# Narrow expert items with the rows stationary, turned one unit later

## The chip, the cores and the metric

The kernel runs on one core of a Trainium2 chip. Its time is device time in microseconds (us), from one launch; lower is better. The engines of the core are TensorE (PE, with its weight loads PEld), VectorE (DVE), ScalarE (ACT), GpSimd (POOL) and SyncE (SP), which issues most of the transfers.

## What is computed

625 nodes with 512 features pass through four layers, each added to its input: a relational graph layer, a two-level mixture of experts, a second graph layer, and a mixture of eight experts in which each node takes two. The change touches only the last:

```python
logits = jnp.einsum('btd,ed->bte', h, w_r) + b_r
topk_vals, topk_idx = jax.lax.top_k(logits, K)            # K = 2 of 8
gates = jax.nn.softmax(topk_vals, axis=-1)
hid = jax.nn.gelu(jnp.einsum('nd,edf->nef', hf, W1) + b1, approximate=False)   # 512 -> 2048
expert_stack = jnp.einsum('nef,efd->ned', hid, W2) + b2                        # 2048 -> 512
...
mixed = jnp.sum(gathered * gates_flat[:, :, None], axis=1).reshape(B, T, d)
return x + mixed
```

The kernel computes an expert only for the nodes that chose it, 1250 rows in all.

## The kernel before

**Items.** The rows of an expert are cut into items of up to 256 slots. A node's row is scattered by POOL to a DRAM buffer, `xg_rows`, at its slot; the first item's rows are picked by matmuls instead (`pick`). For these inputs there are nine items. An item is narrow if it holds at most 128 rows and wide otherwise; in the order of the experts they are N W N W N W W W N. PE reads this from `items` and takes one of two bodies by an If: a narrow one leaves out the second half of the second layer.

**Units.** Each item has 16 units, in `ORDER`: h0 h1 h2 o0 h3 o1 h4 o2 h5 o3 h6 o4 h7 o5 o6 o7. h(q) is 256 of the 2048 hidden columns (first layer), o(q) the same 256 as inputs of the second layer. A unit's weights are 128x1024 f32, 512 KB. SP loads them in pairs; ACT rounds them to a high part (`hi_item`), and the low part is what is left, by POOL for even units and DVE for odd ones. Each product takes three matmuls, high by high, high by low and low by high (`three`). `split_slot` holds eight units, so unit m + 8 is rounded after PE has used unit m.

**First layer.** The weights stand in the array and the rows (`XC`, 256 slots) stream, two halves of 128 hidden columns: 2 x 4 x 3 = 24 matmuls of 256 columns, in narrow items as well. What comes out has hidden columns on partitions. ACT adds the bias and takes the gelu in the bank, and DVE makes the two halves `HD` of it, which stand in the array for the second layer: 12 matmuls of 512 columns, or 6 in a narrow item. After h7 PE transposes the next item's rows (`gather`), and ACT and DVE split them.

**What sets the order.** Each engine runs its own program, in order, and waits on counters: PE on `even_lo` and `odd_lo` (weights), `hd_lo` (hidden halves) and `xc_lo` (rows); ACT on `h_full`, `o_used` and landings; DVE on `gelu_done` and `item_hi`. ACT's program in a unit is: wait for PE's unit, gelu if it is an h, then `hi_item(i, m + DEEP)`. At the end of an item ACT copies the two halves of the output and stores 256 rows.

**Ahead of the items** DVE computes from the counts the first slot of each expert, each row's slot, the picks, and the list of items. PE waits for `first_ready` to learn whether item 0 is wide, and branches.

## Time and profile before

| | us |
|---|---|
| median of three runs | 1036.05 |
| lowest and highest | 1033.78, 1039.02 |
| the profiled execution | 1032.37 |
| its span, first to last instruction | 1030.5 |
| PE busy in it | 912.1 |
| DVE, ACT, POOL busy | 731.2, 450.5, 310.7 |

Durations below are from the one profiled execution, counted from the first instruction. Matmul rows overlap: of 24 matmuls in a row of 2.98 us the last one's end is modelled, so a unit's time is read from start to start. "idle before" is the time for which the engine stood still ahead of a row, with the work that released it.

### The profile page before, as it was taken

How to read it: one execution, taken by the hardware profiler on the slowest of the kernel's cores; microseconds unless marked ns; L12 is line 12 of the kernel's file. 1: busy time of each engine (PE TensorE's matmuls, PEld its weight loads, DVE VectorE, ACT ScalarE, POOL GpSimd, SP SyncE). 2: the span in 40 equal slices, each digit the busy share in tenths (PEclk: the TensorE clock that was granted, in tenths of full speed). 3: DMA queues.
4: the chain of work that ended last, by engine and by line, in shares of the span. 5: the costliest groups of instructions: out<-in, count | busy, mean ns of one | idle time of the engine just before them, and what ended most of it. 6: DMA issues, size and time to landing. Idle time of an engine off the chain costs nothing.

```text
span 1030.5 us, 17303 instructions
## 1 busy us (share of the span) xinstructions
PE 912.1 (89%) x5713; PEld 799.7 (78%) x5714; DVE 731.2 (71%) x1381; ACT 450.5 (44%) x785; POOL 310.7 (30%) x152
## 2 busy tenths in 40 slices
PE   2998998999887998998998858999999999999970
PEld 2876887888666887777878648998999999999960
DVE  7895977766486787897576988865855954555683
ACT  3232755544123343214231145756665665564650
POOL 4243000100000356212111015544644543444453
PEclk9999999999989999999999979999999999999985
DMA  7221100100295422111201108865775775656634
GB/s 249 82 64 60 41 0 1 42 1 1 66 407 201 142 91 64 60 42 60 85 1 62 62 19 292 302 233 187 262 264 197 253 256 191 216 187 221 222 127 146
DMA packets 47229, 140.58 MB, mean 136 GB/s; under 512 B 6577, under 2 KB 6958, under 8 KB 46926
## 3 DMA queue, kind: packets, MB, share of 16 engines
q1 hardware_dynamic: 36930, 124.69, 34.4%
q10 hardware_dynamic: 5772, 10.12, 2.9%
q0 software_dynamic: 4480, 5.14, 1.9%
q8 instruction: 29, 0.48, 0.2%
q14 instruction: 18, 0.15, 0.0%
HBM read 118.18 MB, written 21.75 MB: 136 GB/s over the span
## 4 chain that ended last, share of the span: by engine, by line
PE 63%; DVE 17%; issue 7%; POOL 6%; ACT 2%; DMA 2%; DVEq 1%; ACTq 0%; POOLq 0%; SPq 0%
PE bank L770 52%; PE bank L876 7%; DVE stats L1135 2%; POOL wsp L435 2%; POOL BIG L435 2%; DVE BIG L1128 2%; POOL BIG L467 1%; DVE X L1711 1%; DVE XT L1128 1%; DVE HB L1598 1%; DMA BIG<-og_rows,slot 1%; POOL HB L443 1%; DVE X L1601 1%; PE bank L1048 1%; DMA X<-in_x 1%
## 5 line engine op out<-in xcount | busy, mean ns | idle before, releaser
L770 PE MATMUL bank<-BIG 128*128 128x256 f32 (+4 forms) x1443 | 246.0, 329 | 1.2 <-DVE HB L1665 1.2
L770 PEld LDWEIGHTS bank<-BIG 128*128 128x128 f32 (+2 forms) x1443 | 216.8, 189 | 25.1 <-DVE HB L1665 1.4
L431 POOL TENSOR_TENSOR wsp<-raw,wsp 128x1024 fp32r<-128x1024 f32 x36 | 89.5, 2504 | 434.2 <-ACT wsp L482 434.2
L770 PE MATMUL bank<-wsp,BIG 128*125 128x512 f32 (+1 forms) x612 | 150.7, 395 | 5.1 <-DVE BIG L1128 3.4
L770 PEld LDWEIGHTS bank<-BIG,wsp 128*128 128x128 f32 x1080 | 132.0, 190 | 6.6 <-issue 3.1
L770 PE MATMUL bank<-BIG,wsp 128*128 128x256 f32 x1080 | 132.9, 281 | 3.9 <-DVE wsp L1128 2.9
L770 PEld LDWEIGHTS bank<-wsp,BIG 128*125 128x125 f32 (+1 forms) x612 | 111.9, 186 | 31.4 <-issue 4.6
L482 ACT ACTIVATE wsp<-raw 128x1024 fp32r<-128x1024 f32 x112 | 115.0, 1057 | 44.4 <-PE bank L770 39.0
L770 PE MATMUL bank<-wsp,XT 128*125 128x512 f32 x480 | 117.2, 404 | 3.6 <-DVE XT L1128 2.0
L435 POOL TENSOR_TENSOR wsp<-raw,wsp 128x1024 fp32r<-128x1024 f32 x36 | 86.7, 2409 | 108.2 <-ACT wsp L482 108.2
L770 PEld LDWEIGHTS bank<-wsp,XT 128*125 128x125 f32 x480 | 90.3, 190 | 27.4 <-DVE XT L1128 2.8
L876 PE MATMUL bank<-U,Z 125*125 125x189 f16 (+1 forms) x980 | 85.7, 250 | 16.0 <-DVE U L1426 12.5
L876 PEld LDWEIGHTS bank<-U,Z 125*125 125x125 f16 x980 | 83.5, 139 | 18.5 <-DVE U L1426 14.1
L1421 DVE TENSOR_SCALAR Z<-Z 125x626 f16<-125x626 f16 x196 | 74.0, 402 | 29.5 <-PE bank L876 25.3
L730 ACT ACTIVATE bank<-bank,b1e 128x256 f32<-128x256 f32 x144 | 58.4, 444 | 81.5 <-PE bank L770 81.2
L1128 DVE TENSOR_TENSOR wsp<-raw,wsp 128x1024 fp32r<-128x1024 f32 x40 | 72.2, 1810 | 24.4 <-ACT wsp L482 24.4
L1893 DVE CAST BIG<-bank 128x512 fp32r<-128x512 f32 x72 | 49.4, 686 | 46.6 <-ACT bank L730 46.4
L1128 DVE TENSOR_TENSOR BIG<-U,BIG 125x512 fp32r<-125x512 f32 (+1 forms) x45 | 52.8, 1183 | 41.4 <-ACT BIG L482 41.4
L482 ACT ACTIVATE BIG<-U 128x1024 fp32r<-128x1024 f32 (+1 forms) x64 | 55.7, 884 | 45.5 <-DVE U L1324 32.3
L1128 DVE TENSOR_TENSOR BIG<-bank,BIG 128x512 fp32r<-128x512 f32 (+2 forms) x107 | 70.0, 665 | 5.0 <-ACT BIG L482 2.3
L482 ACT ACTIVATE BIG<-HB 128x1024 fp32r<-128x1024 f32 (+2 forms) x54 | 47.2, 885 | 48.7 <-DVE HB L1665 36.5
L770 PE MATMUL bank<-XT,wsp 128*128 128x314 f32 (+1 forms) x384 | 59.7, 317 | 7.1 <-DVEq L1539 7.1
(254 smaller groups left out, 1109.4 us busy)
## 6 DMA issues: line engine op xcount, KB each, us to landing
raw<-in_wmoe SPq DMA_DIRECT2D x38, 1024.0 KB, 4.9
U<-in_wmoe SPq DMA_DIRECT2D x19, 1024.0 KB, 4.8
raw<-in_wstat SPq DMA_DIRECT2D x36, 512.0 KB, 3.4
HB<-in_wmoe SPq DMA_DIRECT2D x18, 1024.0 KB, 4.8
xg_rows<-BIG SPq DMA_DIRECT2D x1, 6656.0 KB, 23.5
og_rows<-BIG SPq DMA_DIRECT2D x1, 6144.0 KB, 39.1
BIG<-gate_rows ACTq DMA_DIRECT2D x32, 156.5 KB, 3.2
Z<-xg_rows SPq DMA_DIRECT2D x9, 512.0 KB, 5.5
```

Source lines behind the costliest of these rows:

```text
L431: pool.tensor_tensor(low, raw[:, slot, :], hi.bitcast(F32), ALU.subtract).then_inc(weight_lo, 1)
L435: pool.tensor_tensor(split_slot(k, 1), raw_slot(k), split_slot(k, 0).bitcast(F32), ALU.subtract).then_inc((even_lo, odd_lo)[k % 2], 1)
L443: pool.tensor_tensor(HB[0:TP, j, :], HB[0:TP, j, :], rows[:, 2 + g, :], ALU.mult).then_inc(weighed, 1)
L467: pool.indirect_dma_start(GO[:, c, j, :], None, og_rows, bass.IndirectOffsetOnAxis(ap=slot[:, j, c:c + 1], axis=0)).then_inc(go_in[j], 16)
L482: act.activation(dst, src, ACT.Copy).then_inc(sem_, 1)
L730: ins = act.activation(b, b, ACT.Gelu, bias=b1e[:, bass.ds(e * 16 + (2 * q + f), 1)])
L770: last = pe.matmul(o_, l, r, start=start and n == 0 and m == 0, stop=stop and n == len(terms) - 1 and m == 2)
L876: last = pe.matmul(ps[j][0:TP, 0:CW].rearrange("p (r n) -> p r n", r=NR)[:, :, d0:d0 + dw], ohs[:, u, TP * j:TP * j + TP], ohk[:, u, 0:NR ...
L1128: ins = dve.tensor_tensor(dst, src, hi.bitcast(F32), ALU.subtract)
L1135: did(dve.bn_stats(stats[:, j, :], src[0:TP, j, :]))
L1421: source = dve.tensor_scalar(ohs[:, u, 0:NP2], iok[:, 0:NP2], es[:, bass.ds(it * UNR + u, 1)], None, ALU.is_equal)
L1893: dve.tensor_copy(HD[:, q % 3, 0, :, :], b).then_inc(hd_hi, 1)
```

## The change

In narrow items the rows now stand in the array and the weights stream, 256 columns: 4 x 3 = 12 matmuls a first-layer unit. What comes out has slots on partitions. ACT copies it to SBUF (`rows_copied`), PE transposes its two halves back into the first half of the same bank (`h_turned`), and then the gelu and DVE's halves follow, on 128 columns in place of 256. `TURN` says behind which unit PE turns which: h0 behind h1, h1 behind h2, h2 behind h3 and so on, h6 behind h7 and h7 behind o5. On ACT the high part of unit m + 8 stands between the copy and the gelu, but ahead of the first three units' gelus the other way round.

The items are put into another order, so that If and Else are not needed inside a loop: item 0 as it was (the first expert's, narrow if short), then all wide ones, then the narrow ones. Here that is N W W W W W N N N. ACT and DVE get three loops, PE a first item in an If and two loops. DVE's arithmetic for slots and for the list of items is written anew. A narrow item stores 128 rows.

```diff
+TURN = {1: 0, 2: 1, 4: 2, 6: 3, 8: 4, 10: 5, 12: 6, 13: 7}
+        def turned_rows(q):
+            return ps[2 + q % 4][:, 0:256].rearrange("p (a n) -> p a n", a=2)
+        def plain_rows(q):
+            return rows_all[:, q % 3, 0:256].rearrange("p (a n) -> p a n", a=2)
...
 # ScalarE
+            n_wide = act.value_load(items[0:1, NI + 2:NI + 3], min_val=1, max_val=NI)
+            short_first = act.value_load(first_narrow, min_val=0, max_val=1)
+            def narrow_item(i):
                 e = act.value_load(items[0:1, bass.ds(i, 1)], min_val=0, max_val=NX - 1)
                 for m, (kind, q) in enumerate(ORDER):
                     if kind == "h":
                         act.wait_ge(h_full, i * 8 + (q + 1))
+                        copy(plain_rows(q), ps[2 + q % 4][:, 256:512].rearrange("p (a n) -> p a n", a=2), rows_copied)
+                    else:
+                        act.wait_ge(o_used, i * 8 + (q + 1))
+                    if m == PER_ITEM - 1:
...
+                        copy(ysf[:, 0, :], ps[0][:, :], ys_done)
+                    if m > 2:
+                        hi_item(i, m + DEEP)
+                    if m in TURN:
+                        act.wait_ge(h_turned, i * 8 + (TURN[m] + 1))
+                        gelu(i, e, TURN[m], 128)
+                    if m <= 2:
+                        hi_item(i, m + DEEP)
+                    if (kind, q) == ("h", 7):
+                        gathered(i * 2 + 2)
+                store_rows(i, 1)
+            with act.Fori(0, short_first) as i:
+                narrow_item(i)
+            with act.Fori(short_first, n_wide) as i:
...
+            with act.Fori(n_wide, n_items) as i:
+                narrow_item(i)
 # TensorE
+            def narrow_item(i):
+                pe.wait_ge(xc_lo, i * 2 + 2)
+                for m, (kind, q) in enumerate(ORDER):
+                    wh, wl = unit(i, m)
+                    if kind == "h":
+                        three(ps[2 + q % 4][:, 256:512],
+                              [(XC[:, 0, kc, 0:128], XC[:, 1, kc, 0:128], wh[:, kc, :], wl[:, kc, :])
+                               for kc in range(KD)], True, True).then_inc(h_full, 1)
+                        if q == 7:
+                            gather(i * 16 + 16)
+                    else:
+                        second(i, q, wh, wl, 1)
+                    if m in TURN:
+                        t = TURN[m]
+                        pe.wait_ge(rows_copied, i * 8 + (t + 1))
+                        for f in range(2):
+                            last = pe.transpose(turned_rows(t)[:, f, :], plain_rows(t)[:, f, :], ident[:, :])
+                        last.then_inc(h_turned, 1)
-            with pe.If(first > 0):
+            with pe.If(short_first > 0):
                 pick()
-                item(0, 2)
+                narrow_item(0)
             with pe.Else():
                 pick()
-                item(0, 1)
+                wide_item(0)
...
-            with pe.Fori(1, n_items) as i:
-                wide = pe.value_load(items[0:1, bass.ds(i + (NI + 2), 1)], min_val=0, max_val=1)
-                with pe.If(wide > 0):
-                    item(i, 2)
-                with pe.Else():
-                    item(i, 1)
+            n_wide = pe.value_load(items[0:1, NI + 2:NI + 3], min_val=1, max_val=NI)
+            with pe.Fori(1, n_wide) as i:
+                wide_item(i)
+            with pe.Fori(n_wide, n_items) as i:
+                narrow_item(i)
 # VectorE, after the counts (one line of the new arithmetic)
+            dve.tensor_copy(first_narrow, short[0:1, :]).then_inc(first_ready, 1)
...
+                for m, (kind, q) in enumerate(ORDER):
+                    if m in TURN:
+                        hidden_halves(i, TURN[m], turned_rows(TURN[m]), 128)
+                    if m % 2:
+                        odd_low(i, m)
```

**The order on PE, inside the loop over narrow items.** `three` is a MATMUL row of L770 before and of L819 in the changed kernel; `bank` is a PSUM bank, `BIG` holds `XC`, `HD` and half of the weights, `wsp` the other half, `rows` the copied rows. Before, from h2 to h5:

```order
L770 MATMUL bank<-BIG,wsp 128x256 x24
L1084 REGISTER_ALU
L770 MATMUL bank<-wsp,BIG 128x512 x6
L1069 REGISTER_ALU
L770 MATMUL bank<-BIG 128x256 x24
L770 MATMUL bank<-BIG 128x512 x6
```

and of the changed kernel:

```order
L819 MATMUL bank<-wsp,BIG 128x256 x12
L1167 MATMUL bank<-ident,rows 128x128 x2
L1124 REGISTER_ALU
L819 MATMUL bank<-wsp,BIG 128x512 x6
L1116 REGISTER_ALU
L819 MATMUL bank<-BIG 128x256 x12
L1167 MATMUL bank<-ident,rows 128x128 x2
L819 MATMUL bank<-BIG 128x512 x6
```

Each first-layer unit has half the matmuls, and two transposes of the unit before it stand behind.

**The order on PE, at the end of item 0.** Before, the taken body is the Else one, and the loads for the loop follow it at once:

```order
L1061 MATMUL bank<-ident,Z 128x128 x8
L770 MATMUL bank<-BIG 128x512 x18
L1095 UNCONDITIONAL_BRANCH
L1099 TENSOR_LOAD items
L1099 ISA x2
L1100 UNCONDITIONAL_BRANCH
```

and of the changed kernel:

```order
L1110 MATMUL bank<-ident,Z 128x128 x8
L1167 MATMUL bank<-ident,rows 128x128 x2
L819 MATMUL bank<-BIG 128x512 x6
L1167 MATMUL bank<-ident,rows 128x128 x2
L819 MATMUL bank<-BIG 128x512 x12
L1170 UNCONDITIONAL_BRANCH
L1097 MATMUL bank<-BIG 128x256 x40
...
L819 MATMUL bank<-BIG 128x512 x36
L1173 UNCONDITIONAL_BRANCH
L1177 TENSOR_LOAD items
```

The taken body is now the If one, and L1170 leaps over the whole Else body, the second `pick` and a wide item.

**The order on ACT, where item 0 begins.** L482 (L491 in the changed kernel) is `copy`, L730 (L735) the gelu. Before:

```order
L482 ACTIVATE BIG<-U 128x1024 x2
L722 TENSOR_LOAD items
...
L724 TENSOR_LOAD items
L724 ISA x2
L727 ISA
L730 ISA
L730 ACT_TABLE_LOAD
L730 ACTIVATE bank<-bank,b1e 128x256
```

and of the changed kernel:

```order
L491 ACTIVATE BIG<-U 128x1024 x2
L744 TENSOR_LOAD items
L744 ISA x2
L745 TENSOR_LOAD items
L745 ISA x2
L746 TENSOR_LOAD spans
L746 ISA x2
L772 UNCONDITIONAL_BRANCH
L750 TENSOR_LOAD items
L750 ISA x2
L491 ACT_TABLE_LOAD
L491 ACTIVATE rows<-bank 128x256
L491 ACTIVATE wsp<-raw 128x1024
L491 ACTIVATE rows<-bank 128x256
L735 ISA
L735 ACT_TABLE_LOAD
L735 ACTIVATE bank<-bank,b1e 128x128
```

Two more registers are loaded, the first high part of a weight stands ahead of the first gelu, and there are two table loads. The bodies of the other two loops have none; before, the one above was inside the loop over all items.

## Rows read from the trace of the kernel before

**Rows 1.** The page: the chain that ended last, shares of the span by line
```profile
PE bank L770 52%; PE bank L876 7%; DVE stats L1135 2%; POOL wsp L435 2%; POOL BIG L435 2%; DVE BIG L1128 2%; POOL BIG L467 1%; DVE X L1711 1%; DVE XT L1128 1%; DVE HB L1598 1%; DMA BIG<-og_rows,slot 1%; POOL HB L443 1%; DVE X L1601 1%; PE bank L1048 1%; DMA X<-in_x 1%
```

**Rows 2.** Windows, items 0, 2, 3, 8: length; busy PE, PEld, DVE, ACT, POOL; clock; DMA
```profile
625.40:662.60 37.20, 36.60 (x249) 34.29 (x250) 34.76 (x34) 25.92 (x37) 20.47 (x9) 0.95 0.90 321
...
708.40:743.90 35.50, 34.86 (x249) 32.81 (x250) 28.29 (x26) 24.93 (x37) 17.43 (x8) 1.00 0.69 239
743.90:789.60 45.70, 45.70 (x298) 41.62 (x297) 25.17 (x27) 25.91 (x37) 21.17 (x9) 1.00 0.63 224
...
961.50:996.30 34.80, 34.80 (x249) 32.40 (x247) 28.40 (x26) 25.09 (x37) 17.95 (x9) 1.00 0.55 199
```

**Rows 3.** Timeline, narrow item 4: start, length, engine, line, out<-in, count, [idle before, releaser]
```profile
810.80 1.56 PE L770 MATMUL bank<-wsp,BIG 128*128 128x512 f32 x6
...
812.21 2.98 PE L770 MATMUL bank<-BIG,wsp 128*128 128x256 f32 x24
...
812.97 2.42 POOL L435 TENSOR_TENSOR wsp<-raw,wsp 128x1024 fp32r<-128x1024 f32 x1 [1.80 <-ACT wsp L482]
813.87 2.60 DVE L1128 TENSOR_TENSOR wsp<-raw,wsp 128x1024 fp32r<-128x1024 f32 x1 [0.30 <-ACT wsp L482]
...
815.03 1.57 PE L770 MATMUL bank<-wsp,BIG 128*128 128x512 f32 x6
815.33 0.81 ACT L730 ACTIVATE bank<-bank,b1e 128x256 f32<-128x256 f32 x2 [1.49 <-PE bank L770]
816.06 2.00 ACT L482 ACTIVATE wsp<-raw 128x1024 fp32r<-128x1024 f32 x2
...
819.30 1.03 PE L1061 MATMUL bank<-ident,Z 128*128 128x128 f32 x8
...
820.10 4.36 PE L770 MATMUL bank<-BIG 128*128 128x512 f32 x18
...
823.35 1.62 DVE L1128 TENSOR_TENSOR BIG<-HB,BIG 128x1024 fp32r<-128x1024 f32 x1
...
824.34 2.90 POOL L435 TENSOR_TENSOR BIG<-U,BIG 128x1024 fp32r<-128x1024 f32 x1 [0.46 <-ACT BIG L482]
```

**Rows 4.** Lines 714 and 1863: copies and subtractions of 256 columns, ns min/median/max
```profile
L714 ACT ACTIVATE BIG<-bank x4: 378/388/405, 622.0 to 622.9; 128x256 fp32r<-128x256 f32 x4
...
L1863 DVE TENSOR_TENSOR BIG<-bank,BIG x4: 411/412/424, 622.7 to 623.7; 128x256 fp32r<-128x256 f32 x4
```

**Rows 5.** Timeline, PE and ACT, where item 0 begins
```profile
625.43 10.25 PE L770 MATMUL bank<-BIG,wsp 128*128 128x256 f32 x72 [2.95 <-DVE wsp L1128]
...
630.30 1.28 ACT L730 ACT_TABLE_LOAD   x1
...
635.60 1.06 ACT L482 ACTIVATE wsp<-raw 128x1024 fp32r<-128x1024 f32 x1 [3.19 <-DMA raw<-in_wmoe]
...
636.24 0.94 PE L770 MATMUL bank<-wsp,BIG 128*128 128x512 f32 x3 [0.57 <-issue]
```

**Rows 6.** Windows with the granted clock (PEclk), ahead of and in item 0
```profile
588.00:592.00 4.00, 2.60 (x13) 2.08 (x14) 3.86 (x7) 0.71 (x3) 0.00 (x0) 1.00 0.00 0
626.00:628.00 2.00, 2.00 (x15) 2.00 (x14) 2.00 (x3) 0.67 (x1) 1.70 (x2) 0.69 0.81 205
628.00:630.00 2.00, 2.00 (x11) 2.00 (x11) 2.00 (x3) 2.00 (x3) 0.62 (x1) 0.50 0.87 188
```

**Rows 7.** Lines 1092, 1102, 1099: branches and a load of PE's sequencer, ns min/median/max
```profile
L1092 PEldq COMPARE_BRANCH  x1: 3419/3419/3419, 611.9 to 611.9; - x1
...
L1102 PEldq COMPARE_BRANCH  x13: 87/169/3323, 662.1 to 958.8; - x13
...
L1099 PEldq TENSOR_LOAD <-items x1: 303/303/303, 660.4 to 660.4; - x1
```

**Rows 8.** Timeline, DVE, first operation of the slots' arithmetic
```profile
609.70 0.16 DVE L1790 TENSOR_SCALAR cum<-bank 128x8 f32<-128x8 f32 x1
```

**Rows 9.** Timeline, ACT, the second output copy of the last item
```profile
996.92 0.59 ACT L482 ACTIVATE Z<-bank 128x512 f32<-128x512 f32 x1
```

162 lines of the change are left out of this document (98 added, 64 removed).

## The prediction

> **What bounds the kernel now.** I read the chain of work that ended last first: line 770, the three-pass matmuls of TensorE (PE), holds 52% of the span [rows 1]. Then a table of windows, one for each of the nine items of the expert stage, 625.4 to 996.3 us. In eight of them PE is busy for all but 0.6 us at most; four are narrow (0, 2, 4, 8), five wide; the rows show 35.5 for item 2 and 34.8 for item 8 (item 4 too), and 45.7 for a wide one [rows 2]. The stage is 371 of the 1030.5 us of the span, and PE sets it; only item 0 is something else: it has 0.90 of the DMA engines' time and ends 2 us late. So the change must be read as: what does PE save in the narrow items, and which engine is late next. For that I took the timeline of one narrow item, all engines [rows 3].
>
> One narrow pair is a first-layer unit of 24 matmuls (812.21 to 815.03: 2.82 us, 0.1175 each) and a second-layer unit of 6 (810.80 to 812.21: 1.41). Eight pairs and the 0.80 us gather (819.30 to 820.10) make 34.6, the window's 34.8.
>
> **What the change does, part by part.**
>
> *First-layer units of narrow items.* 12 matmuls of 256 columns in place of 24 of the same shape: 12 x 0.1175 = 1.41, saves 1.41 a unit. Two turns are added; the nearest row has eight 128x128 transposes in 0.80 us [rows 3], so 0.20 a unit. PE alone would need 8 x (1.41 + 0.20 + 1.41) + 0.80 = 25.0 us an item, against (35.5 + 34.8 + 34.8) / 3 = 35.03 in items 2, 4 and 8. That is the lower bound of an item.
>
> The Trainium skill has a rule against this part ("TensorE: Matmul & The Clock Gate", Part 4): a transposing matmul takes about 275 ns inside a kernel and doesn't count as activity for the clock. By it a turn would cost 0.55 and three items 8 us more; the gather's row speaks for 0.10 a transpose, and the sum goes by that.
>
> *The round trip of a pair.* T is the moment at which PE turns from h(q+1) to the next instruction. ACT starts 0.30 after the matmul row that follows a first-layer unit (815.03 and 815.33 [rows 3]); I take 0.40, from that row's weight load on. ACT copies (0.39, the 256-column row of [rows 4]), makes a high part (1.06; two in 2.01, so 0.95 to the next start) and runs two 128-column gelus: a pair of 256-column ones is 0.81 [rows 3], and I take 0.60. So gelu(q) is done at T + 2.35. DVE's two halves are 0.41 each by the nearest 256-column row [rows 4]: hidden rows ready at T + 3.25. PE wants them after turn, o(q-1), h(q+2), turn: T + 3.22. So the turn one step later just hides the trip; a pair is 3.02 to 3.07.
>
> *The lock between DVE and GpSimd.* This is the next bound. POOL subtracts an even unit in 2.42, DVE an odd one. DVE's row started at 813.87 and took 2.60 while POOL ran until 815.39: 1.52 of waiting and 1.08 of work. The other way round POOL started 824.34 during DVE's row that ended 824.97, and took 2.90: it ended 2.27 after DVE [rows 3]. They exclude each other, so a pair costs at least 2.27 + 1.08 = 3.35, and 2.42 + 1.08 = 3.5 if neither waits at the door. Before, the pair of 4.23 covered this; now it doesn't. I take 3.4 a pair in the middle of an item.
>
> *Both ends of an item, which have no unit in front to hide the trip.* With E the end of h7: gather to E + 0.80, turn 6, o5 to 2.41, turn 7 to 2.61. ACT reaches gelu(6) at 2.30, then copies the gathered rows (two of 0.60), and gelu(7) ends 4.85. So o6 starts at 3.27 (PE waits 0.7) and o7 at 5.85 (waits 1.2), ending 7.26. ACT empties the bank, issues the store and is ready at 10.5: copy(0) is done at 10.9, turn 0 waits 0.8 for it and o0 another 0.9: o0 starts at 13.7. From o0 five second-layer and five first-layer units (14.1) and four turns (0.8) follow, and from the third pair on the lock's 3.4 stands for 3.02, 0.37 each, 1.1: the next E is at 29.7. **A narrow item is 29.7 us**: 25.0, 3.6 at the ends, 1.1 from the lock. Three of them save 3 x (35.03 - 29.7) = **16.0**. Their transfers would be 9.2 MB in 29.7 us, 310 GB/s: item 0 had 321 [rows 2], so DMA allows it. Low parts are made eight units ahead, so landings have time.
>
> *The table loads.* The order shows none in the wide and the last loop (before: one an item), and two in item 0. That takes 1.28 us of ACT from items 1 to 8, off the path in wide ones; my ends above are already without it.
>
> *Item 0.* It is narrow, but its weights aren't there. ACT's part of units 8 and 9 waits for a landing until 635.60 [rows 5]. Before, gelu(0) ran ahead of that wait, behind the table load, at 631.6, and PE had 24-matmul units to bridge it, so o0 started at 636.24, waiting 0.57. Now h0 and h1 are over by 629; copy(0) comes after a table load and two more register loads (I guess 635), and hi(8), queued in front of gelu(0), blocks ACT: hi(8) to 636.6, copy(1) 637.0, table 638.3, gelu(0) 638.9, halves 639.8. o0 starts at 639.9, 3.7 later. From there 20.3 us of matmuls, gather and turns, 1.9 for the two waits before o6 and o7, about 1 from the lock, and a slow clock. For that: PE sat 2.95 us idle before 625.43, and the granted clock was 0.69 and 0.50 in 626 to 630, and full soon after [rows 5, 6]: 0.62 + 1.0, about 1.7 us lost. I add 2. End of o7 at 665.1 instead of 662.6.
>
> *The jump.* Item 0 now is the body behind If, and PE must leap over the Else body. Such leaps have rows: the one to the Else body took 3.42 us, and L1102, thirteen times, 0.17 in the middle but 3.32 once [rows 7]; I take this for the first leap over a body, behind the first wide item, since item 2 behind it is 0.7 longer than item 8 [rows 2]. Two register loads of 0.30 with their checks (0.65 each) and the loop's head follow, some 2.1 with the rest. PE's sequencer gets past the last wait of item 0 only 0.07 before o7 starts, so item 1 starts 3.4 + 2.1 - 1.5 = 4.0 after o7 ends; before, 0. PE idle for 4 us costs the clock again, 1.8. So item 0 and the passage lose 2.5 + 4.0 + 1.8 = **8.3**. That first leap with its 0.7 goes, and is in the 35.03; the 3.42 one goes too, since the branch now falls through.
>
> *The slots' arithmetic on DVE.* 18 small operations stand where 9 were up to the slots, in 11 steps for 7. An operation takes 0.16 [rows 8], with what follows it some 0.2 a step and 0.1 for one beside it: about +1.5 for the slots. It hides: PE was in its branch until 615.3 (611.9 + 3.4 [rows 7]), and what PE needs for the picks comes 1.5 later, at 615.0. PE starts at 615.0, **-0.4**. Uncovered it would cost 1.5. The item list is shorter by about 0.9, so weights leave some 0.6 later, behind POOL's row scatter.
>
> *The tail.* The second copy of the last item (0.59, half of it beside the first) is gone [rows 9] and the store is half as large: **-0.9**, between 0.5 and 1.3.
>
> Sum: -16.0 + 8.3 - 0.4 - 0.9 = **-9.0 us** on a span of 1030.5. The profiled execution took 1032.4 in all, 1.9 around the span, and lies below the median of the runs (1036.05, from 1033.8 to 1039.0). I carry the difference over to the median: 1036.05 - 9.0 = **1027.0**. Between bounds: items at 28.4 (no lock) to 31.5 make -20 to -10.5; item 0 and the passage +4 to +11; with the rest, -17 to -1.
>
> **Rivals.**
>
> *The leap is cheap.* [...] If this leap costs the 0.17 of the median row, item 1 starts 0.9 after o7, too short for the clock to fall: 3.2 + 1.8 come back, 1022. Against it: both rows of a first leap.
>
> *The lock doesn't bite and the ends are short.* DVE and POOL fall into step, ACT keeps up: items of 28, -5 more, 1022 too, or less.
>
> *Slower: the hidden rows land behind a locked low part.* DVE works in order: halves(q), then the odd low part. If ACT reaches gelu(q) just after DVE has begun a blocked low part, the halves wait up to 2.6 - 0.9 = 1.7 (I take 1.3), PE waits for them, and this holds in each pair, since the phase is the same. A pair then is 3.4 + 1.3 = 4.7, an item 29.7 + 5 x 1.3 = 36.2, and three of them 3.5 longer than before; with 8.3 - 1.3 it is +10.5, 1046. It decides at a pair of 3.4 + (32.7 - 29.7) / 5 = 4.0, where an item of 32.7 only pays for item 0. For it: the slack of the trip is nil. Against: POOL starts at T + 1.85, DVE's part then ends at T + 5.3, before the next gelu at T + 3.4 + 2.35.
>
> *Washed out.* Idle at the ends (3.6 of 8 us) pulls the clock down in each narrow item, 1.7 each, and item 0 loses 2 more: -2, 1034. A stretch of 4 us with 2.60 busy kept the full clock [rows 6], so this is less likely.
>
> *It doesn't do what it says* would be an order that still has 24 matmuls a unit; the order has 12.
>
> **How the numbers follow.** Forecast 1027 (1022.5 to 1031) 0.48; cheap leap 0.12; no lock 0.10; washed out 0.17; slower 0.13. About 0.5% (5.2 us) is what a measurement of this kernel can tell from no change. Faster by more: 0.12 + 0.10 + 0.46 = 0.68; within: 0.19; slower: 0.13. The range takes in the fast rivals and most of the wash: 1018 to 1037.
>
> **What would show each step.** Narrow items 6 to 8 of 29.7, with first-layer units of 1.41 and PE waiting for DVE's halves; DVE's odd parts at 2.6 and the sum of POOL and DVE parts near 3.4 a pair; in item 0 a PE gap from 629 to 635, o0 near 640; a branch of 3.3 on PE at its end and 4 us of gap; wide items at 45.7. I'm wrong if a pair is over 4, if the clock falls in items 6 to 8, or if item 1 starts with no gap.

## The result, and the profile after

| | before | after |
|---|---|---|
| median of the four runs beside each other | 1034.91 | 1020.92 |
| lowest and highest | 1031.8, 1039.02 | 1019.33, 1022.87 |
| the profiled execution | 1032.37 | 1020.81 |
| its span | 1030.5 | 1018.7 |

The ratio is 0.9863, with a 95% interval of 0.9823 to 0.9903: 14 us faster. The forecast was 1027.0, with 1018 to 1037 around it. The two profiled spans differ by 11.8.

The page of the changed kernel, the chain that ended last, by line:

```profile
PE bank L819 49%; PE bank L925 7%; DVE BIG L1205 3%; DVE stats L1212 2%; DVE wsp L1205 2%; POOL wsp L444 1%; POOL BIG L444 1%; POOL BIG L476 1%; DVE X L1788 1%; DVE XT L1205 1%; DVE HB L1675 1%; DMA BIG<-og_rows,slot 1%; POOL HB L452 1%; DVE X L1678 1%; PE bank L1097 1%
```

The three-pass matmuls hold 49% in place of 52% [rows 1], and DVE's low parts and halves (L1205, "DVE BIG" and "DVE wsp") are now on the chain with 5%, against 2% for the same line (L1128) on BIG.

The windows answer to [rows 2]. The columns are the same; the items are 0, 1 (wide), 6 and 8 (narrow), each up to the start of the next:

```profile
625.43:668.06 42.63, 30.57 (x168) 26.32 (x169) 30.97 (x35) 29.66 (x48) 27.82 (x11) 0.84 0.90 322
668.06:715.39 47.33, 47.33 (x296) 43.26 (x297) 22.61 (x25) 22.72 (x33) 18.22 (x8) 0.96 0.50 181
...
898.23:927.37 29.14, 26.44 (x169) 22.91 (x168) 23.95 (x26) 24.58 (x44) 22.47 (x9) 1.00 0.85 307
...
956.32:985.18 28.86, 26.41 (x169) 22.71 (x167) 23.98 (x26) 24.09 (x43) 23.28 (x9) 1.00 0.68 248
```

A narrow item takes 29.0 us (29.14, 28.95 and 28.86) where it took 35.03, and PE is idle in 2.5 to 2.7 of them, by these rows. The granted clock stays full in all three. Item 0 is 5.4 longer than before. The wide item behind it is 1.6 longer than the other wide ones (45.70 to 45.73, at a clock of 1.00); its own clock is 0.96.

For the sum I count from a fixed point ahead of the stage, the first matmul that counts the slots. It starts at 607.75 before and at 608.07 after, and the program ahead of it is the same. From there to the end it was 422.75 and is 410.6:

| from the counting matmul, us | forecast | measured |
|---|---|---|
| narrow items 6 to 8 | -16.0 | 3 x 35.03 to 86.95: **-18.1** |
| item 0, passage and slow item 1 | +8.3 | (42.63 - 37.2) + (47.33 - 45.7): **+7.1** |
| start of h0 | -0.4 | 17.36 for 17.68: **-0.3** |
| tail | -0.9 | 33.5 for 34.2: **-0.7** |
| sum | -9.0 | **-12.1** |

**Inside a narrow item.** The timeline of item 6 (start, length, engine, line, tiles, count, [idle before, releaser]); it answers to [rows 3]:

```profile
900.60 1.23 DVE L1205 TENSOR_TENSOR BIG<-U,BIG 128x1024 fp32r<-128x1024 f32 x1 [5.27 <-ACT BIG L491]
...
901.69 0.44 PE L1167 MATMUL bank<-ident,rows 128*128 128x128 f32 x2 [0.45 <-ACT rows L491]
...
904.50 1.66 PE L819 MATMUL bank<-wsp,BIG 128*128 128x512 f32 x6 [0.77 <-DVE BIG L1205]
...
907.57 3.06 PE L819 MATMUL bank<-BIG 128*128 128x512 f32 x18
...
910.60 1.63 PE L819 MATMUL bank<-BIG 128*128 128x512 f32 x6
...
912.08 3.17 POOL L444 TENSOR_TENSOR BIG<-U,BIG 128x1024 fp32r<-128x1024 f32 x1 [0.18 <-ACT BIG L491]
...
913.45 0.38 PE L1167 MATMUL bank<-ident,rows 128*128 128x128 f32 x2
...
913.69 2.63 DVE L1205 TENSOR_TENSOR BIG<-U,BIG 128x1024 fp32r<-128x1024 f32 x1
...
913.92 3.01 PE L819 MATMUL bank<-wsp,BIG 128*128 128x512 f32 x18
...
914.88 0.59 ACT L735 ACTIVATE bank<-bank,b1e 128x128 f32<-128x128 f32 x2
...
916.25 0.41 DVE L1973 CAST BIG<-bank 128x256 fp32r<-128x256 f32 x1
...
917.26 1.64 PE L819 MATMUL bank<-wsp,BIG 128*128 128x512 f32 x6
...
920.17 1.03 PE L1110 MATMUL bank<-ident,Z 128*128 128x128 f32 x8
...
922.65 0.38 PE L1167 MATMUL bank<-ident,rows 128*128 128x128 f32 x2
...
923.93 1.61 PE L819 MATMUL bank<-BIG 128*128 128x512 f32 x6 [0.91 <-DVE BIG L1205]
```

From o0 to o1 and o2 a pair takes 3.07 and 3.03, then 3.32 and 3.34 (910.60 to 913.92 to 917.26). A turn costs 0.14 where PE doesn't wait behind it; in front of o3 it is 0.47 from turn to matmul, 0.33 of it a wait. The rows say for what. POOL's part of 912.08 ends at 915.25, and DVE's, begun at 913.69, at 916.32: DVE waits 1.56 for POOL and works 1.07, as in the rows of before. Where POOL is idle the same subtraction takes 1.23 in all (900.60). The gelu is done at 915.47, but DVE's halves (L1973) start only at 916.25.

**Item 0.** PE and ACT in the changed kernel, where [rows 5] shows before:

```profile
630.20 1.28 ACT L491 ACT_TABLE_LOAD   x1 [0.33 <-issue]
631.50 0.38 ACT L491 ACTIVATE rows<-bank 128x256 f32<-128x256 f32 x1
634.58 1.06 ACT L491 ACTIVATE wsp<-raw 128x1024 fp32r<-128x1024 f32 x1 [2.70 <-DMA raw<-in_wmoe]
...
635.93 1.28 ACT L735 ACT_TABLE_LOAD   x1
637.22 0.60 ACT L735 ACTIVATE bank<-bank,b1e 128x128 f32<-128x128 f32 x2
...
631.93 0.69 PE L1167 MATMUL bank<-ident,rows 128*128 128x128 f32 x2 [3.53 <-ACT rows L491]
...
638.84 1.62 PE L819 MATMUL bank<-wsp,BIG 128*128 128x512 f32 x3 [2.19 <-issue]
```

The order of events is the forecast one: the landing of unit 8's weights (634.58) stands ahead of the first gelu, and o0 starts at 638.84, 4.26 later. It is only unit 8's high part that stands there. In the code of narrow items the gelu of h0 comes ahead of the high part of unit 9, and the gelu of h1 ahead of that of unit 10; from unit 11 on the high part comes first.

**The leap.** The branch L1170, ns min/median/max of its two executions, and PE at item 1:

```profile
L1170 PEldq COMPARE_BRANCH  x2: 83/2096/4108, 611.6 to 662.2; - x2
...
668.06 4.11 PE L819 MATMUL bank<-BIG,wsp 128*128 128x256 f32 x20 [4.29 <-issue]
```

The branch took 0.083 where it fell through and 4.11 where it leapt over the Else body. PE stood still for 4.29. For 4 us after it the granted clock was 0.58: most of that time at the lower of the two levels, 1.2 GHz, and full (2.4 GHz) behind it:

```profile
668.06:672.06 4.00, 4.00 (x21) 4.00 (x22) 0.00 (x0) 0.00 (x0) 0.00 (x0) 0.58 0.81 314
```

### The profile page after: what moved, and what is told of

It is laid out like the page before. It is cut to its first block, busy times and chain, and to the rows that moved or that the text cites. A ratio compares the mean times of both kernels' runs of the same rounds, so it can differ in the third digit from the quotient of the medians.

```text
span 1018.7 us, 16642 instructions
## 1 busy us (share of the span) xinstructions
PE 883.0 (87%) x5393; PEld 764.6 (75%) x5393; DVE 708.7 (70%) x1388; ACT 443.4 (44%) x806; POOL 324.7 (32%) x152
## 4 chain that ended last, share of the span: by engine, by line
PE 60%; DVE 21%; issue 6%; POOL 4%; ACT 3%; DMA 2%; DVEq 1%; ACTq 1%; POOLq 0%; SPq 0%
PE bank L819 49%; PE bank L925 7%; DVE BIG L1205 3%; DVE stats L1212 2%; DVE wsp L1205 2%; POOL wsp L444 1%; POOL BIG L444 1%; POOL BIG L476 1%; DVE X L1788 1%; DVE XT L1205 1%; DVE HB L1675 1%; DMA BIG<-og_rows,slot 1%; POOL HB L452 1%; DVE X L1678 1%; PE bank L1097 1%
## 5 line engine op out<-in xcount | busy, mean ns | idle before, releaser
L819 PE MATMUL bank<-BIG 128*128 128x256 f32 (+4 forms) x1299 | 233.7, 337 | 6.2 <-DVE BIG L1205 5.0
L440 POOL TENSOR_TENSOR wsp<-raw,wsp 128x1024 fp32r<-128x1024 f32 x36 | 89.6, 2509 | 434.4 <-ACT wsp L491 434.4
L819 PEld LDWEIGHTS bank<-BIG 128*128 128x128 f32 (+2 forms) x1299 | 200.6, 190 | 32.1 <-issue 7.5
L819 PE MATMUL bank<-wsp,BIG 128*125 128x512 f32 (+2 forms) x852 | 184.2, 368 | 12.5 <-DVE BIG L1205 5.7
L819 PEld LDWEIGHTS bank<-wsp,BIG 128*128 128x128 f32 (+1 forms) x852 | 143.5, 190 | 42.3 <-issue 14.3
L491 ACT ACTIVATE wsp<-raw 128x1024 fp32r<-128x1024 f32 x112 | 116.5, 1057 | 46.4 <-PE bank L819 40.2
L444 POOL TENSOR_TENSOR wsp<-raw,wsp 128x1024 fp32r<-128x1024 f32 x36 | 93.7, 2607 | 91.4 <-ACT wsp L491 91.3
L819 PE MATMUL bank<-wsp,XT 128*125 128x512 f32 x480 | 117.1, 404 | 3.6 <-DVE XT L1205 2.0
L819 PEld LDWEIGHTS bank<-wsp,XT 128*125 128x125 f32 x480 | 90.3, 190 | 27.5 <-DVE XT L1205 2.8
L1205 DVE TENSOR_TENSOR wsp<-raw,wsp 128x1024 fp32r<-128x1024 f32 x40 | 69.8, 1751 | 26.5 <-ACT wsp L491 26.2
L735 ACT ACTIVATE bank<-bank,b1e 128x256 f32<-128x256 f32 (+1 forms) x144 | 51.7, 401 | 68.4 <-PE bank L819 68.4
L1205 DVE TENSOR_TENSOR BIG<-U,BIG 125x512 fp32r<-125x512 f32 (+1 forms) x45 | 51.2, 1147 | 43.1 <-ACT BIG L491 43.0
L1973 DVE CAST BIG<-bank 128x512 fp32r<-128x512 f32 (+1 forms) x72 | 40.9, 568 | 55.8 <-ACT bank L735 55.7
L819 PEld LDWEIGHTS bank<-BIG,wsp 128*128 128x128 f32 x600 | 74.2, 191 | 5.9 <-issue 4.7
L819 PE MATMUL bank<-BIG,wsp 128*128 128x256 f32 x600 | 74.7, 283 | 4.3 <-issue 4.3
L491 ACT ACTIVATE BIG<-U 128x1024 fp32r<-128x1024 f32 (+1 forms) x64 | 56.1, 884 | 49.3 <-DVE U L1401 32.2
L491 ACT ACTIVATE BIG<-HB 128x1024 fp32r<-128x1024 f32 (+2 forms) x54 | 47.6, 885 | 48.3 <-DVE HB L1742 36.6
L819 PE MATMUL bank<-XT,wsp 128*128 128x314 f32 (+1 forms) x384 | 59.7, 317 | 7.2 <-DVEq L1616 7.2
L1205 DVE TENSOR_TENSOR BIG<-bank,BIG 128x512 fp32r<-128x512 f32 (+3 forms) x107 | 61.5, 585 | 5.0 <-ACT BIG L491 2.3
```

The lines of the kernel that those rows point to most:

```text
L440: pool.tensor_tensor(low, raw[:, slot, :], hi.bitcast(F32), ALU.subtract).then_inc(weight_lo, 1)
L444: pool.tensor_tensor(split_slot(k, 1), raw_slot(k), split_slot(k, 0).bitcast(F32), ALU.subtract).then_inc((even_lo, odd_lo)[k % 2], 1)
L491: act.activation(dst, src, ACT.Copy).then_inc(sem_, 1)
L735: ins = act.activation(b, b, ACT.Gelu, bias=b1e[:, bass.ds(e * 16 + (2 * q + f), 1)])
L819: last = pe.matmul(o_, l, r, start=start and n == 0 and m == 0, stop=stop and n == len(terms) - 1 and m == 2)
L1205: ins = dve.tensor_tensor(dst, src, hi.bitcast(F32), ALU.subtract)
```

## The experiments

"Item 0" below is from the start of its h0 to the start of item 1, and "from the count" is the time from the first counting matmul to the end. In the changed kernel these are 42.63 and 410.6.

### 1. The other body behind the branch

```diff
-            with pe.If(short_first > 0):
+            with pe.If(short_first < 1):
                 pick()
-                narrow_item(0)
+                wide_item(0)
             with pe.Else():
                 pick()
-                wide_item(0)
+                narrow_item(0)
```

> The changed kernel with the two bodies of item 0 swapped: If holds the wide one, Else the narrow one that runs, so that PE leaps ahead of the picks and not behind item 0. My theory, the leap costs time where nothing covers it: the 3.4 us leap stands again at 612 us, where PE waits for DVE anyway (picks at 615.5, 0.2 later), and behind item 0 the loop's loads follow at once. The gap of 4.3 us between items 0 and 1 goes, and item 1 (47.3 us in the changed kernel) is 45.7 again, since the clock doesn't fall: 4.3 + 1.6 - 0.2 = 5.7 us less than the changed kernel, a span near 1013.0, and 17 less than the kernel before. Rival, the gap is the register loads and the loop's entry, and the leap is a by-row: 2 us of gap stay and item 1 stays at 47: 1016 to 1018.

Measured: 405.5 from the count, 5.2 less; 0.9843 [0.9805, 0.9881] of before. The leap and item 1's start:

```profile
L1170 PEldq COMPARE_BRANCH  x1: 3400/3400/3400, 615.9 to 615.9; - x1
...
670.13 2.03 PE L819 MATMUL bank<-BIG,wsp 128*128 128x256 f32 x15 [0.23 <-issue]
```

The leap moved ahead of the picks, where DVE's arithmetic covers it; the gap shrank to 0.23 and item 1 to 45.83. Gap and clock together are 4.1 + 1.5 = 5.6 us, against 5.8 in the forecast, and they repeat: in experiments 7 to 10, which have this edit too, item 1 follows without a gap and takes 45.7 to 45.8. The rest doesn't come out at nothing piece by piece, only in the sum: o7 of item 0 ends 1.9 later, counted alike, since the weights of unit 8 landed 1.9 later (28.4 from the count, for 26.5), and h0, the narrow items and the tail are 0.7, 0.4 and 1.0 shorter. Experiment 10 says how much of that is one execution against another. The median, 1020.17, isn't to be told from the changed kernel's 1020.92: for this edit alone the 5.2 stands in one trace, not in the times.

### 2. No low parts on DVE in narrow items

```diff
-                        odd_low(i, m)
+                        dve.wait_ge(item_hi, i * PER_ITEM + (m + DEEP + 1))
+                        dve.nop().then_inc(odd_lo, 1)
```

> The changed kernel, but in narrow items DVE leaves out the low parts of the odd units (its counter goes on, the low part in the slot is an old one), so that nothing on DVE excludes POOL's subtraction. My theory of the lock: in the changed kernel three of the five middle pairs of a narrow item take 3.3 us in place of 3.03, and they go to 3.03; o0, o6 and o7 wait for gelus, not for the lock, and keep their waits (0.77, 0.90, 0.36): a narrow item of 28.1 in place of 28.95, with item 0 some 3 us less than the changed kernel in all, a span near 1015.5. Rival, the long pairs come from ACT's queue (copy, high part, gelu in turn): nothing changes, 1018 to 1019. Rival, DVE is what the ends wait for too: the waits before o6 and o7 go as well, 4 x 1.2 more, near 1011.

Measured: 408.5 from the count, 2.1 less where some 3 were expected; 0.985 [0.9817, 0.9884] of before, with a median of 1020.87 that is the changed kernel's. Narrow items take 28.2, 27.9 and 27.8 in place of 29.1, 28.95 and 28.9. Its PE rows in item 6, from o0:

```profile
909.02 1.67 PE L819 MATMUL bank<-wsp,BIG 128*128 128x512 f32 x6 [0.74 <-DVEq L1993]
...
912.09 3.06 PE L819 MATMUL bank<-BIG 128*128 128x512 f32 x18
...
915.12 1.63 PE L819 MATMUL bank<-BIG 128*128 128x512 f32 x6
...
918.11 3.03 PE L819 MATMUL bank<-wsp,BIG 128*128 128x512 f32 x18
```

Each pair is 2.99 to 3.07 now, the forecast 3.02 to 3.07. DVE's odd low parts are worth about 1.0 an item, 0.7 of it in the pairs (o0 to the gather is 15.0 for 15.7). This run takes away the wait for POOL and DVE's own work together; that most of it is the wait is read from the rows of item 6, 2.63 beside POOL and 1.23 without it. The ends didn't keep their waits as expected: o6 waits 0.22 for 0.91 and o7 0.83 for 0.37. The items' 3.0 don't show in full because item 0 is 44.6 here, with a leap of 6.26.

### 3. The turn at once, behind its own unit

```diff
-TURN = {1: 0, 2: 1, 4: 2, 6: 3, 8: 4, 10: 5, 12: 6, 13: 7}
+TURN = {0: 0, 1: 1, 2: 2, 4: 3, 6: 4, 8: 5, 10: 6, 12: 7}
```

> The changed kernel with each unit's rows turned right behind their own first-layer unit, not one unit later. My theory, the step later is what hides the trip through ACT: PE now stands after each first-layer unit for ACT's start and copy, 0.3 + 0.39 and a little, some 0.8 us, eight times an item. The gelus come earlier, so the waits before o6 and o7 (1.25 together) and at o0 go, and the lock's 0.9 hides in the longer pairs: 8 x 0.8 - 1.25 - 0.8 - 0.9 = 3.5 more an item, 32.4 in place of 28.95; over three items +10, item 0 about the same: a span near 1029, about as the kernel before. Rival, the reorder window of PE or a quick ACT hides it: 0.3 a unit or less, and the ends gain: 1017 or below.

Measured: 419.8 from the count, narrow items 31.5; 0.9986 [0.9967, 1.0005] of before, so nearly the whole gain is gone. PE in item 8:

```profile
975.46 0.44 PE L1167 MATMUL bank<-ident,rows 128*128 128x128 f32 x2 [0.47 <-ACT rows L491]
...
979.18 0.44 PE L1167 MATMUL bank<-ident,rows 128*128 128x128 f32 x2 [0.47 <-ACT rows L491]
```

PE waits for ACT's copy at each turn, and a pair takes 3.72. Turning one unit later is worth 2.5 an item.

### 4. The order of the items alone

The first-layer units, the copies and the turns of the kernel before stand in the loops of the changed one:

```diff
-                        three(ps[2 + q % 4][:, 256:512],
-                              [(XC[:, 0, kc, 0:128], XC[:, 1, kc, 0:128], wh[:, kc, :], wl[:, kc, :])
+                        for f in range(2):
+                            last = three(halves(2 + q % 4)[:, f, :],
+                                         [(wh[:, kc, 128 * f:128 * f + 128], wl[:, kc, 128 * f:128 * f + 128],
...
-                    if m in TURN:
...
```

> The changed kernel's order of items, loops and slots, with the old computation in narrow items (24 matmuls a first-layer unit, no turning, gelu and halves on 256 columns). It isolates the order. My theory: item 0 as before, then a leap of about 4.1 us, of which the sequencer's lead of 2.2 covers a part: 4.1 + 2.1 - 2.2 = 4.0 of gap, 1.6 of slow clock; the 0.7 in item 2 goes, the tail gains 0.5 to 0.8: +4 on the kernel before, a span near 1034.5. The narrow computation alone then is worth about 16 us against this one. Rival, the order is neutral or good by itself (no table loads, no If): 1029 to 1030, and the gain of the change is smaller than its narrow items show.

Measured: 428.4 from the count, 5.6 more than before; 1.0067 [1.0045, 1.0089] of it. Item 0 to the start of item 1 is 43.7, item 1 is 47.9, and narrow items are the old 34.7. PE at o0 and at item 1:

```profile
643.00 1.64 PE L813 MATMUL bank<-wsp,BIG 128*128 128x512 f32 x6 [2.03 <-issue]
...
674.44 1.86 PE L813 MATMUL bank<-BIG,wsp 128*128 128x256 f32 x7 [4.97 <-issue]
```

So the new order costs 5.6: item 0 and item 1 lose 6.5 and 2.2, and some 3 come back at h0, in the narrow items and in the tail. The rows stationary bring 5.6 + 12.1 = 17.7, nearly all of it in the narrow items (34.7 to 29.0, three times). Item 0 is slower here than before though its units are the old ones: the gelu of h0 stands behind ACT's four register loads (3.3 us), DVE makes its halves behind three of its own, o0 waits 2.03 for them, and the leap stands behind the item.

### 5. The last two turns one unit earlier

```diff
-TURN = {1: 0, 2: 1, 4: 2, 6: 3, 8: 4, 10: 5, 12: 6, 13: 7}
+TURN = {1: 0, 2: 1, 4: 2, 6: 3, 8: 4, 10: 5, 11: 6, 12: 7}
```

> In the changed kernel PE waits 0.91 us before o6 and 0.37 before o7 in each narrow item, since turn 6 stands behind h7 and turn 7 behind o5, with no first-layer unit in front of them. Here turn 6 stands behind o4 and turn 7 behind h7, one unit earlier each. If these waits are the round trip of the copy, the turn and the gelu, both go: a narrow item takes 29.0 - 1.25 = 27.7 us, the four of them give back 5.0, and the stage ends 5 us earlier than in the changed kernel: 405.6 us from the first row that counts the slots to the end, in place of 410.6. Against it: turn 6 behind o4 needs copy(6), which ACT can do only 0.4 after h6's matmuls; o4 (1.41) hides that. The rival: PE then waits the same time at the other side of the item, before turn 0, since ACT and DVE, not PE, set the length of the end (ACT there has seven copies and gelus, two copies of rows and one of the output): an item stays at 28.7 or more, and less than 1.5 us in all is won.

Measured: 403.6 from the count (expected 405.6), narrow items 27.3, 26.8 and 26.7 (expected 27.7); 1017.98 us, 0.9824 [0.9784, 0.9865]. PE at the end of item 8, from the gather on:

```profile
975.20 1.04 PE L1110 MATMUL bank<-ident,Z 128*128 128x128 f32 x8
...
976.21 4.34 PE L819 MATMUL bank<-BIG 128*128 128x512 f32 x18
```

o5, o6 and o7 run in one piece, and nothing new appears ahead of turn 0: the rival falls. The gain is larger than the "idle before" of 0.91 and 0.37. That column counts from the modelled end of the matmul before. From start to start, turn 7 to o6 was 1.28 where 0.14 does, and o6 to o7 (923.93 + 1.61 + 0.38) was 1.99 where 1.41 does: 1.14 + 0.58 = 1.7. In items 7 and 8 the wait ahead of turn 0 (0.37 and 0.27 in the changed kernel) is gone as well.

### 6. The gelus ahead of the landings, in all narrow items

```diff
-                    if m <= 2:
-                        hi_item(i, m + DEEP)
+                    if m == 2:
+                        for k in range(3):
+                            hi_item(i, k + DEEP)
```

> In item 0 of the changed kernel the first gelu waits behind the high part of unit 8, whose weights land only 26.5 us after the first row that counts the slots; so o0 starts at +30.8. Here, in narrow items, the high parts of units 8, 9 and 10 all stand behind the gelu of h1. Then the landing holds up no gelu: gelu(0) can follow copy(0), turn 0 at about +23.9 and the table load, at about +26; o0 starts at +27.5, 3.3 us earlier. But the weights of the units 8 to 10 are then the next bound: their high parts are needed for h5, eight units later, some 14 us after o0, so they don't bind. Expected: item 0 is 39.5 in place of 42.6, and the leap behind it starts as much earlier. In narrow items 6 to 8 o0 waits 0.77 in the changed kernel, part of it for the high part of unit 8 (1.06) in front of gelu(0): this goes, -0.5 an item. In all -4.5 us, 406 from the first counting row to the end. The rival: what delays item 0 is the transfers (0.90 of the DMA engines' time), which PE meets some units later: then PE waits later in item 0 by what o0 gained, and item 0 stays over 42.

A miss: 420.0 from the count, 9.4 more than the changed kernel, with item 0 at 43.9 and narrow items at 31.6 to 32.3; 0.9976 [0.995, 1.0002] of before. Item 8:

```profile
971.28 0.60 ACT L735 ACTIVATE bank<-bank,b1e 128x128 f32<-128x128 f32 x2
...
971.80 3.90 ACT L491 ACTIVATE wsp<-raw 128x1024 fp32r<-128x1024 f32 x4
...
973.84 2.58 DVE L1206 TENSOR_TENSOR wsp<-raw,wsp 128x1024 fp32r<-128x1024 f32 x1 [2.67 <-ACT wsp L491]
...
975.59 0.38 ACT L491 ACTIVATE rows<-bank 128x256 f32<-128x256 f32 x1
...
976.34 0.41 DVE L1974 CAST BIG<-bank 128x256 fp32r<-128x256 f32 x1
...
977.35 3.04 PE L820 MATMUL bank<-BIG 128*128 128x512 f32 x18 [2.63 <-DVE BIG L1206]
```

I had looked at which matmuls need the high parts, and not at what stands behind them. The wait of 2.63 at o1 is for DVE's halves of h1. Their gelu is done at 971.88, but in DVE's program the low part of unit 9 comes first; that waits for its high part, begins at 973.84, runs against POOL, and the halves start only at 976.34. Four high parts in one piece on ACT also hold up the copy of h3's rows (975.59) and the gelu of h2. The low parts then come late, and DVE and POOL run against each other through the whole item: from o1 (977.35) on every pair is 3.31 to 3.34. o0 itself waits 0.26 in place of 0.77, which is what I had expected.

### 7. Experiments 1, 5 and 6 together

> Three edits together: the body that item 0 takes stands behind the branch (no leap behind it; -5.2 us by its own run), the turns of h6 and h7 one unit earlier, and the gelus of h0 and h1 ahead of the high parts of units 8 and 9. If the three lie in different places they add up: -5.2 - 5.0 - 4.5 = -14.7 on the changed kernel's 410.6, that is 396 us from the first counting row to the end, and a median near 1006. If the end of a narrow item is set by ACT and DVE, the first term alone stays and the median is near 1014.

Measured: 406.1 from the count, against 396 expected; 0.9815 [0.9774, 0.9856]. Narrow items are 30.0, 3.2 longer than in experiment 5: that is experiment 6's price. Item 0 is 37.5, the shortest so far; of the 5.1 that it gained against the changed kernel 4.3 is the gap behind it. The median is 1018.29, against 1006 expected.

### 8. The same, with the gelus first in item 0 alone

```diff
-                    if m == 2:
+                    if m == 2 and start:
                         for k in range(3):
                             hi_item(i, k + DEEP)
+                    if m <= 2 and not start:
+                        hi_item(i, m + DEEP)
```

> The three edits together, with one difference: the high parts of units 8 to 10 stand behind the gelu of h1 in item 0 alone; in narrow items 6 to 8 they stand where the changed kernel has them. In the run of the three edits item 0 took 37.5 us and the narrow items 30.0 each, against 26.7 in the run with the turns earlier alone. If the 3.3 us an item come from the late high parts (POOL's and DVE's low parts then start later and alternate through the whole item), they go in items 6 to 8 and the gain in item 0 stays: 406.1 - 3 x 3.2 = 396.4 us from the first counting row to the end, a median near 1008. If the narrow items stay at 30, the edits disturb each other in another way. If item 0 is 41 again, the late high parts were not what shortened it.

Measured: 396.4 from the count, as expected; 1010.52 us, 0.9763 [0.9735, 0.9791] of before. So the narrow items' 3.2 came from the late high parts. Items 1 and 7:

```profile
665.01:710.85 45.84, 45.84 (x298) 41.77 (x297) 25.64 (x27) 24.25 (x35) 21.15 (x9) 1.00 0.66 230
...
921.00:947.80 26.80, 25.91 (x170) 23.03 (x170) 24.47 (x27) 24.07 (x43) 23.91 (x9) 1.00 0.95 341
```

Item 1 follows item 0 with no gap and at a full clock, and the narrow items take 26.8 and 26.7. The version is 14 us from the count below the changed kernel. In item 7 the DMA engines are at 0.95, so the transfers leave PE little room there; no run tests that.

### 9. Register loads of ACT moved away from item 0

```diff
+            act.wait_ge(first_ready, 1)
+            short_first = act.value_load(first_narrow, min_val=0, max_val=1)
             for b in range(2):
                 act.wait_ge(xt_full, b + 1)
...
-            n_items = act.value_load(items[0:1, NI + 1:NI + 2], min_val=1, max_val=NI)
-            n_wide = act.value_load(items[0:1, NI + 2:NI + 3], min_val=1, max_val=NI)
-            short_first = act.value_load(first_narrow, min_val=0, max_val=1)
```

> As the run before it, and ACT loads the register that says whether item 0 is narrow ahead of its copies of XC, and the two that say how many items there are behind item 0. Then one register load of four stands between ACT's last high part and its table load ahead of item 0. In the runs so far these four took from 2.1 us (the changed kernel) to 4.5 (the run without DVE's low parts), and copy(0) and turn 0 stood behind them. Expected: copy(0) and turn 0 come 1.5 to 3 us earlier, item 0 takes 35 to 36 in place of 37.5, and the time from the first counting row is 394.5 to 395. The rival: the loads are slow because ACT's sequencer waits for something else (a busy engine, the memory), then the one load that is left takes longer and item 0 keeps its 37.5; or the landing of unit 8 at +28.4 sets item 0's length.

Measured: 395.3 from the count and 35.9 for item 0, at the edge of what was expected; 0.9748 [0.9703, 0.9792], not to be told from experiment 8 by medians (1010.82 and 1010.52). PE at turn 0:

```profile
638.02 0.52 PE L1171 MATMUL bank<-ident,rows 128*128 128x128 f32 x2 [2.54 <-ACT rows L491]
```

The wait ahead of turn 0 is 2.54, against 4.23 in experiment 8.

### 10. Experiments 1 and 5 alone, profiled twice

The edits of experiments 1 and 5, with the gelus where the changed kernel has them; the second text is of the second execution.

> The run of the three edits with the gelus of h0 and h1 behind the high parts of units 8 and 9 again, in item 0 too: only the other body behind the branch and the two earlier turns are left. It says what the gelu-first order in item 0 is worth. With it (run e8) item 0 took 37.2 us and the time from the first counting row was 396.4. The branch swapped alone gave an item 0 of 41.1, and of that the earlier turns take 1.7 at o6 and o7, by narrow items 6 to 8. Theory one: the order in item 0 brings what is left, 2.2 us, since the first gelu doesn't wait for the landing at +28.4; then item 0 is 39.4 here and the time from the first counting row 398.6. Theory two: it brings nothing, since PE waits for the same weights or at o1 for ACT's high parts in one piece; the run with the earlier turns alone had 3.6 less at item 0 without its gap, 1.9 more than the 1.7, at a faster clock behind o0. Then item 0 is 37.3 and the time 396.5.

> The same kernel as in the run before it, a second profiled execution. It shows how much item 0 differs between two executions of one kernel: if the landing of unit 8 and ACT's register loads vary as they do between the kernels so far (loads 2.1 to 4.5 us in all), item 0 differs by up to 1 us; if item 0 is the same within 0.2, differences of more than that between kernels are theirs.

Measured: item 0 took 38.35 and 41.11, and the times from the count are 398.6 and 401.8. The medians are 1011.39 (0.9758 [0.9732, 0.9783]) and 1011.14, the same as in experiments 8 and 9. The high part of unit 8 on ACT in the first execution, and then, in the second, PE at turn 0, the high part of unit 8, and PE at o0:

```profile
640.01 1.06 ACT L491 ACTIVATE wsp<-raw 128x1024 fp32r<-128x1024 f32 x1 [1.43 <-DMA raw<-in_wmoe]
...
636.27 0.69 PE L1167 MATMUL bank<-ident,rows 128*128 128x128 f32 x2 [7.63 <-ACT rows L491]
...
640.27 1.06 ACT L491 ACTIVATE wsp<-raw 128x1024 fp32r<-128x1024 f32 x1 [4.05 <-DMA raw<-in_wmoe]
...
644.53 2.90 PE L819 MATMUL bank<-wsp,BIG 128*128 128x512 f32 x6 [2.19 <-issue]
```

So item 0 of one and the same kernel ends 3.9 us apart (55.0 and 58.9 from the count), and I had allowed for 1. The four register loads took 4.1 in the first execution and 6.0 in the second, but they aren't what sets o0. In both, ACT is through with them and then stands waiting for unit 8's weights, which land at 27.5 and at 32.3 from the count. The traces of the other kernels say the same. In all seven executions in which turn 0 stands behind h1 and the gelu of h0 behind the high part of unit 8, o0 starts 4.26 after that landing:

| from the count, us | unit 8's weights landed | o0 started |
|---|---|---|
| changed kernel | 26.5 | 30.8 |
| the same, experiment 11 | 26.8 | 31.1 |
| experiment 1 | 28.4 | 32.7 |
| experiment 2 | 28.3 | 32.6 |
| experiment 5 | 26.5 | 30.7 |
| experiment 10, first | 27.5 | 31.8 |
| experiment 10, second | 32.3 | 36.6 |

The transfer itself differs: it was issued at 18.6 and took 7.9 in the changed kernel, and in experiment 10 it was issued at 17.9 and at 19.0 and took 9.6 and 13.4. Why it takes longer in one execution than in another is open.

With the gelus first o0 no longer hangs on the landing: it starts at 29.7, 29.1 and 28.4 in experiments 7 to 9. But then PE waits 1.9 to 2.1 at o1, as in experiment 6, and item 0 ends at 54.1, 53.7 and, with the loads moved, 52.5. Experiment 5 has the old order and an early landing, and its o7 ends at 52.1. Part of that is the clock: in the 4 us from o0 on it was granted 1.00 there, and 0.50 and 0.57 in experiment 10, so from o0 to the end of item 0 took 21.4, against 23.2 and 22.3. Neither of the two theories can be told from the other by these traces, since landing and clock differ between them; that the gelus first pay where the weights land late is argued and not shown. The medians don't tell the orders apart. What repeats are the narrow items (27.3, 26.8 and 26.7 in each of the five executions that have experiment 5's turns and the old gelus there), the gap and the clock of item 1. Experiments 1 and 5 together bring nearly all of the gain, and their interval lies clear of the changed kernel's.

### 11. The changed kernel once more

> The changed kernel once more, for a second profiled execution. Two executions of one kernel with the other body behind the branch differed by 3.9 us at the end of item 0, counted from the first counting row, and the leap over the wide body has taken 3.97 to 6.38 us in six kernels. If both vary by execution and not by kernel, the leap here is anywhere between 4 and 6.4 (not 4.11 again within 0.1), item 0 ends 54 to 58 us after the first counting row, and the time from that row to the end is 409 to 415; the narrow items are 29.0 again within 0.1, and the median is 1020 to 1024. If they belong to the kernel, item 0 is 42.6 within 0.2 and the leap 4.1.

Measured: 1023.25 us, 0.9873 [0.9843, 0.9903]; 409.9 from the count, item 0 42.3, narrow items 29.1, 28.7 and 28.8. The leap and the gap:

```profile
L1170 PEldq COMPARE_BRANCH  x2: 83/2319/4555, 614.7 to 664.4; - x2
...
670.79 10.28 PE L819 MATMUL bank<-BIG,wsp 128*128 128x256 f32 x72 [4.77 <-issue]
```

The leap and the gap vary by execution (4.56 and 4.77, for 4.11 and 4.29), and every other part of the sum repeats within 0.8.

## Why the prediction was right, and where its sizes were off

The sign, the range and each mechanism of the forecast came out. The median is 6.1 below the number (3.8 in the repeat); 3.1 of that are in the sum, and the rest is the base that the sum was carried to.

**First-layer units and turns: right.** An item's own matmuls were put at 25.0. Item 7 has 28.95; the waits from start to start are 0.5 at turn 0, 1.0 at o0, 1.1 at o6, 0.6 at o7, and 0.7 of lock; 25.1 is left. The Trainium skill ("TensorE: Matmul & The Clock Gate", Part 4) would have had 0.55 a turn; the rows show 0.14 to 0.20. The other half of that rule, on the clock, no run here can show: the turns are a small part of PE's time, and the clock stays at 1.00 in items 6 to 8.

**The round trip: right.** 3.02 to 3.07 was forecast for a pair, and 3.03 stands where DVE and POOL don't meet. Experiment 3 shows what the later turn is worth.

**The lock: right in kind, too large.** "From the third pair on the lock's 3.4 stands for 3.02, 0.37 each" was to make 1.1. It costs 0.7 in the pairs, since a locked pair is 3.33 and the last stretch, o4 and h7 before the gather, is 2.91 and not locked.

**The ends: 3.2 for 3.6.** Turn 0 lost 0.5 where I had 0.8 and o0 1.0 where I had 0.9; o6 lost 1.1 where I had 0.7, and o7 0.6 where I had 1.2. Experiment 5 takes the last two away and shows that they are the turns' place.

**The first narrow sum** was therefore 0.7 an item too high, 2.1 of the 3.1.

**Item 0: the mechanism right, 1.2 too pessimistic with the passage.** o0 was forecast for 639.9 and came at 638.84, because unit 8's weights landed a microsecond earlier than before (634.58 for 635.60), and the waits ahead of o6 and o7 were less. The end of o7 is 1.2 later than before, not 2.5. The step from the landing to o0 was forecast at 4.3 and is 4.26 in seven executions, so the path is shown. My guess for copy(0) behind the register loads was off, 635 for 631.50; it cost nothing, because the gelu waited for the landing anyway. That the landing came near the time of before is in part luck: by experiments 10 and 11 the end of item 0 moves by 1 to 4 us from one execution to another.

**The leap: right, by a choice of row that was lucky in its size.** 3.4 was taken from two rows of before; this one took 4.11 (4.56 in the repeat), and the gap was 4.29 (4.77) for 4.0. The clock cost 1.6 for 1.8. The cheap leap falls. The Trainium skill ("Advanced Engine Details and Errata", Control Flow Timing) gives about 108 ns for a compare-and-branch. The one that falls through takes 83 ns here, which is of that size; one that leaps over a body for the first time is not.

**Slots and tail: right.** -0.3 for -0.4, and -0.7 for -0.9; the tail alone is 1.0 shorter again in experiment 1, so its agreement is no better than that. The added steps of the slots' arithmetic stayed hidden behind what PE waits for.

**The base.** I carried the -9.0 to the median of three runs, 1036.05. Laid on the profiled execution, 1032.37, it would have given 1023.4. The part ahead of the stage is the same program in all kernels here, yet in the profiled executions it took from 607.75 us (before) to 614.23 (experiment 9). Two executions of one kernel differ alike (612.47 and 607.93 in experiment 10). So single times of this kernel move by some microseconds for a reason outside of the change, and a sum of the stage compares better from the counting matmul. Why that part differs wasn't studied.

**Rivals.** "No lock" is half true: the ends and the lock were shorter than forecast, but experiment 2 shows the lock. "Washed out" falls by the clock of 1.00. "Slower" was nearer than I gave it: its mechanism is there. The halves do wait behind a locked low part, 0.8 us in the pair shown (915.47 to 916.25), not the 1.3 that I took. But this is how the lock itself reaches PE, and not a price on top of it: the pair is 3.33 with it, where the rival had 4.7.

## What to carry to other kernels

When a unit on the bounding engine is halved, work out the round trip through the other engines and place the dependent step so that one unit stands in front of it; then look at both ends of the loop, where no unit stands in front, and pull the last steps forward. An If whose taken body is followed by a long other body costs a leap right behind the work: put the body that runs for the usual inputs into the branch that ends the block, so that the leap falls where the engine waits anyway. And an operation that may be late (a rounding behind a landing) is safe behind the work that others wait for only as long as nothing urgent is queued behind it, on its own engine or on one that waits for it in order: in experiment 6 it was DVE's queue that made PE wait.
